# Tanh, new part and state in SBUF instead of PSUM in the closing halves of an attention GRU

**Trace summary.** How to read it: one execution, slowest core, us unless ns; L and a number is a source line. 1 busy time by engine, 2 the same in 40 slices (tenths; PEclk the granted TensorE clock), 3 DMA queues, 4 the chain that set the end, 5 groups by cost and what they waited for, 6 DMA issues and landing times.

```text
span 2159.9 us, 38648 instructions
## 1 busy us (share of the span) xinstructions
PE 2090.9 (97%) x10884; PEld 1744.2 (81%) x10884; DVE 1770.0 (82%) x5279; ACT 1282.5 (59%) x2235; POOL 1106.0 (51%) x947
## 2 busy tenths in 40 slices
PE   6889899999999999999999999999999999999998
PEld 6779899898777777777777777777777777777777
DVE  7989899898777777787777777777778777778777
ACT  1012222114777777777777777777777777777766
POOL 0013323234666666666566666666666666666654
PEclk9999999999999999999999999999999999999999
DMA  9999999998334234323423432342343234234220
GB/s 403 430 429 429 427 400 429 389 426 311 138 133 159 97 121 143 124 97 130 161 97 121 145 122 97 129 162 97 121 138 129 97 126 165 97 121 136 92 74 35
DMA packets 101197, 414.74 MB, mean 192 GB/s; under 512 B 5272, under 2 KB 53016, under 8 KB 79912
## 3 DMA queue, kind: packets, MB, share of 16 engines
q1 hardware_dynamic: 101160, 414.31, 50.0%
HBM read 412.95 MB, written 1.34 MB: 192 GB/s over the span
## 4 chain that ended last, share of the span: by engine, by line
PE 87%; DVE 5%; DMA 5%; issue 2%; ACT 1%; POOL 0%; DVEq 0%; SPq 0%; POOLq 0%; ACTq 0%
PE h_ps L563 6%; PE xg_ps L601 5%; DMA pair_buf<-in_pair_a 5%; PE xg_ps L603 4%; PE xg_ps L602 4%; PE r_ps L611 4%; PE r_ps L607 4%; PE u_ps L611 4%; PE r_ps L603 4%; PE u_ps L608 4%; PE r_ps L601 4%; PE u_ps L607 4%; PE u_ps L602 4%; PE r_ps L602 4%; PE u_ps L601 4%; PE hg_ps L608 4%
## 5 line engine op out<-in xcount | busy, mean ns | idle before, releaser
L428 POOL TENSOR_TENSOR x_lo<-pair_buf,x_hi 128x512 fp32r<-128x512 f32 (+1 forms) x394 | 497.2, 1262 | 613.6 <-ACT x_hi L881 613.6
L471 POOL TENSOR_TENSOR ua<-u,att_all 128x512 f32<-128x512 f32 (+1 forms) x399 | 500.8, 1255 | 44.0 <-ACT u L872 41.5
L863 ACT ACTIVATE xg_ps<-xg_ps,w_nat 128x512 f32<-128x512 f32 (+1 forms) x399 | 258.1, 647 | 363.4 <-PE xg_ps L603 363.3
L1103 DVE SCALAR_TENSOR_TENSOR keep<-ua,h_ps 128x512 f32<-128x512 f32 (+1 forms) x398 | 266.1, 669 | 230.8 <-POOL ua L471 228.5
L872 ACT ACTIVATE u<-u_ps,gate_bias 128x512 f32<-128x512 f32 (+1 forms) x423 | 282.4, 668 | 99.0 <-PE u_ps L611 97.5
L1124 DVE TENSOR_TENSOR h_lo<-h_ps,h_hi 128x512 fp32r<-128x512 f32 (+1 forms) x397 | 267.6, 674 | 82.6 <-ACT h_hi L877 78.2
L867 ACT ACTIVATE r<-r_ps,gate_bias 128x512 f32<-128x512 f32 (+1 forms) x423 | 281.9, 666 | 82.6 <-PE r_ps L611 64.0
L1119 DVE SCALAR_TENSOR_TENSOR xg_ps<-hg_ps,w_nat,r 128x512 f32<-128x512 f32 (+1 forms) x399 | 291.3, 730 | 2.6 <-issue 1.2
L1113 DVE TENSOR_TENSOR h_ps<-xg_ps,keep 128x512 f32<-128x512 f32 (+1 forms) x396 | 269.8, 681 | 13.5
L1108 DVE TENSOR_TENSOR xg_ps<-ua,xg_ps 128x512 f32<-128x512 f32 (+1 forms) x399 | 267.7, 671 | 6.8 <-ACT xg_ps L863 6.5
L1054 DVE CUSTOM_DVE_ANT_0 prod_junk<-h_ps,pair_buf 128x128 f32<-128x128 f32 x800 | 236.8, 353 | 25.8 <-PE h_ps L563 24.5
(11 more groups left out here) (112 smaller groups left out, 4343.9 us busy)
## 6 DMA issues: line engine op xcount, KB each, us to landing
pair_buf<-in_pair_a SPq DMA_DIRECT2D x40, 2560.0 KB, 17.4
att_all<-att_dram SPq DMA_DIRECT2D x76, 1280.0 KB, 8.0
pair_buf<-in_pair_b SPq DMA_DIRECT2D x30, 2560.0 KB, 12.8
pair_buf<-in_pair_b SPq DMA_DIRECT2D x40, 1280.0 KB, 9.5
pair_buf<-in_pair_a SPq DMA_DIRECT2D x38, 640.0 KB, 5.2
pair_buf<-in_pair_a SPq DMA_DIRECT2D x36, 512.0 KB, 4.7
pair_buf<-in_pair_b SPq DMA_DIRECT2D x10, 1536.0 KB, 10.1
pair_buf<-in_pair_b SPq DMA_DIRECT2D x10, 1024.0 KB, 12.1
```

The costliest lines, as they stand in the source:

```text
L428: nc.gpsimd.tensor_tensor(x_lo[s][:, cols], x[:, cols], x_hi[s][:, cols].bitcast(F32), ALU.subtract)\
L471: nc.gpsimd.tensor_tensor(ua_sb[q][:, cols], u_sb[q][:, cols], att_bc[g][:, c, since(g, t) % TC, cols], ALU.mult)\
```

**Timings so far.**

- median of three runs: 2158.88 us
- profiled execution, its span: 2161.71 us, 2159.9 us
- busy TensorE, VectorE, ScalarE, GpSimd: 97%, 82%, 59%, 51% of the span
- closing halves, 128x256: VectorE reset product L1119: 28, mean 482 ns
- VectorE keep L1103, state L1113 into h_ps, into h_fin: mean 420, 432, 424 ns
- VectorE low part L1124, new part L1108: mean 424, 429 ns
- GpSimd ua L471, x_lo L428: mean 731, 739 ns
- from 2045 us on: TensorE's weight loads for xg_ps waited for L1119: 12.2 us in 29 waits

**Task.**

```python
aw = jnp.einsum('bti,hi->bth', targets, W_w) + W_b
att = jax.nn.softmax(jnp.sum(aw * history_states, -1, keepdims=True), axis=1)
xu, xr, xg = (jnp.einsum('bth,oh->bto', history_states, w) + b for w, b in ...)
def step(h, xs):
    xu_t, xr_t, xg_t, a_t = xs
    u = sigmoid(xu_t + h @ hu_w.T + hu_b) * a_t
    r = sigmoid(xr_t + h @ hr_w.T + hr_b)
    g = tanh(xg_t + r * (h @ hg_w.T + hg_b))
    return (1.0 - u) * h + u * g, None
h, _ = jax.lax.scan(step, h0, xs)
out = jnp.concatenate([h, targets[:, 0]], axis=-1) @ ln2_w.T + ln2_b
```

**Change tried.** In the closing halves the tanh writes `g_end`, a tile in SBUF (the space of a tile that is no longer used), in place of the bank `xg_ps`. The new part is made in place there, and the state is written to `h_end`, the SBUF tile `h_fin[1]`, in place of the bank `h_ps[1]`. The high and low part of the state, the next keep (from the third half on) and the closing matmuls read it there. So new part, state, low part and keep have both inputs in SBUF; the reset product still reads and writes PSUM. Number, order and waits of the instructions stay.

```diff
+        g_end = attT_lo[:, 0, :]
+        h_end = h_fin[1]
...
-            def round_state(g, cols, made):
+            def round_state(g, cols, made, h=None):
                 act.wait_ge(h_done, made)
-                nc.scalar.activation(h_hi[g][:, cols], h_ps[g][:, cols], ACT.Copy).then_inc(hh_done, 1)
+                nc.scalar.activation(h_hi[g][:, cols], (h if h is not None else h_ps[g])[:, cols], ACT.Copy).then_inc(hh_done, 1)
...
-                    candidate(n - 1, q, xg_ps[q], SIDE[1 - q])
+                    candidate(n - 1, q, g_end, SIDE[1 - q])
...
-                    round_state(1, SIDE[1 - q], n - 1 - MAIN + 2)
+                    round_state(1, SIDE[1 - q], n - 1 - MAIN + 2, h_end)
...
-            candidate(ENDS - 1, 0, xg_ps[0], SIDE[1])
+            candidate(ENDS - 1, 0, g_end, SIDE[1])
...
-            def new_part(n, q, cols):
+            def new_part(n, q, cols, new=None):
+                new = new if new is not None else xg_ps[q]
                 dve.wait_ge(g_done, n + 1)
-                nc.vector.tensor_tensor(xg_ps[q][:, cols], ua_sb[q][:, cols], xg_ps[q][:, cols], ALU.mult)\
-                    .then_inc(ug_done, 1)
-
-            def state(n, q, dst, cols):
+                nc.vector.tensor_tensor(new[:, cols], ua_sb[q][:, cols], new[:, cols], ALU.mult).then_inc(ug_done, 1)
+
+            def state(n, q, dst, cols, new=None):
+                new = new if new is not None else xg_ps[q]
                 dve.wait_ge(ug_done, n - (MAIN - 1))
-                nc.vector.tensor_tensor(dst[:, cols], xg_ps[q][:, cols], keep_sb[q][:, cols], ALU.subtract)\
+                nc.vector.tensor_tensor(dst[:, cols], new[:, cols], keep_sb[q][:, cols], ALU.subtract)\
                     .then_inc(h_done, 1)
...
-            def low_state(g, cols, rounded):
+            def low_state(g, cols, rounded, h=None):
+                h = h if h is not None else h_ps[g]
                 dve.wait_ge(hh_done, rounded)
-                nc.vector.tensor_tensor(h_lo[g][:, cols], h_ps[g][:, cols], h_hi[g][:, cols].bitcast(F32),
+                nc.vector.tensor_tensor(h_lo[g][:, cols], h[:, cols], h_hi[g][:, cols].bitcast(F32),
                                         ALU.subtract).then_inc(hl_done, 1)
...
-                    low_state(1, SIDE[1 - q], n - 1)
-                keep_part(n, 1 - q, h_ps[1], SIDE[q], n - MAIN)
-                new_part(n, 1 - q, SIDE[q])
-                state(n, 1 - q, h_fin[1] if e >= 2 * SOLO - 2 else h_ps[1], SIDE[q])
+                    low_state(1, SIDE[1 - q], n - 1, h_end)
+                keep_part(n, 1 - q, h_end if e > 1 else h_ps[1], SIDE[q], n - MAIN)
+                new_part(n, 1 - q, SIDE[q], g_end)
+                state(n, 1 - q, h_end, SIDE[q], g_end)
```

**Outcome.** Run time stayed within half a per cent, up by 0.26%.

The changed kernel took 2165.17 us (median of 8 runs, 2163.76 to 2166.63), the kernel before 2159.09 us beside it: the medians lie 6.1 us apart. The ratio is put at 1.0026 with an interval of 1.0017 to 1.0035, which is 3.7 to 7.6 us slower. The profiled executions took 2163.78 us with a span of 2162.0 us, and 2161.71 us with a span of 2159.9 us.

What follows compares the result with a forecast made beforehand. It took VectorE's and GpSimd's mutual exclusion to bound the last 28 halves: 0.7 to 0.97 us more each, times 28, 20 to 27 us, somewhat less if partial; forecast 2178 us, range 2163 to 2187 us.

Steps and rivals of the forecast that it cites:

- the four VectorE operations get two SBUF inputs: In the closing halves low part, keep, new part and state, each with an input in PSUM before, read only SBUF.
- such an operation and a GpSimd operation reading SBUF exclude each other: In the closing halves, VectorE operations with two SBUF inputs and GpSimd's two 0.74 us products cannot overlap; 0.77 for slower.
- the small direct terms: Per closing half: tanh 27 ns shorter loop cost, claimed as gain, less 13 ns for new part and state; 14 ns net.
- the step that took the half's length as the sum of the six operations expected to exclude each other: Closing half: 4 x 0.42 + 2 x 0.74 = 3.2 us against 2.48 us, only the reset product free to overlap.
- The second count of 3.45 us: Length of a closing half if GpSimd's x_lo also gets in ahead of keep; 0.97 us over 2.48 us.
- a partial exclusion: In the closing halves VectorE and GpSimd exclude each other only partly; loss somewhat less than 20 to 27 us.

**Why the prediction had the direction right and the size wrong.**

The prediction was 2178 us, a loss of 19 us; measured were 2165.17 us against 2159.09 us.

**Main cause: the low part of the state stands behind GpSimd's ua product.** With the state in SBUF the low part reads two SBUF tiles, and so does ua (the product of update gate and attention). Begun inside ua, the low part ends 0.28 us after ua's end, however early it began. The last matmul of the reset gate needs it, ScalarE then does the reset sigmoid, the rounding of x and the update sigmoid in that order, and the next ua needs the last of these: a loop of 2.72 to 2.75 us per half where the old loop (reset product, candidate matmuls, tanh, new part, state) took 2.48 us. From the first to the last reset product of the closing halves that makes 74.16 us for 68.43 us, and the kernel went from 2159.09 to 2165.17 us. With only the state put back into PSUM the stretch took 69.06 us (the kernel 2161.27 us, ratio to the kernel before 1.0003, 0.9993 to 1.0013); with x_lo (the low part of x) done by a memset, so that nothing but the low part of the state is held up, still 74.25 us.

**Right: that the four VectorE operations get two SBUF inputs, and that such an operation and a GpSimd operation reading SBUF exclude each other.** Keep went from 420 to 850 ns and the low part from 424 to 623 ns, x_lo from 739 to 903 ns. It is no partial slowing: in every half where the two met, the VectorE operation that came second ended 0.27 to 0.29 us after GpSimd's, whether it had begun 0.26 or 0.45 us into it. With a memset in x_lo's place keep took 413 ns, and the low part, whose end ran beside the memset, still ended 0.28 us after ua. The Trainium skill, page "SBUF — State Buffer", section "Who interferes with whom", states that a VectorE instruction with two SBUF inputs contends with a GpSimd instruction that reads SBUF and not with one that only writes; the traces agree (keep 850 ns beside x_lo; the low part lost nothing to the memset, its 0.28 us behind ua being the same as without one). The Trainium skill, same page, section "Terms", calls the lock exclusive and held for the full instruction; here the held operation lost less than its own length, since it needed 0.28 us and not 0.42 us after the other's end. That a fixed part of it passes during the wait would explain this, but no run tests it.

**Right: the small direct terms.** A net 14 ns per half was forecast, the tanh's 27 ns less a little on VectorE. With the state back in PSUM and the tanh in SBUF the half is 2.51 us, 23 ns more. In the changed kernel itself the tanh is off the binding loop: with tanh and new part back in PSUM the kernel still took 2164.87 us.

**Wrong: the step that took the half's length as the sum of the six operations expected to exclude each other, 4 x 0.42 us on VectorE + 2 x 0.74 us on GpSimd = 3.2 us, and from it 20 us.** (The second count of 3.45 us, with x_lo ahead of keep, gives no terms and cannot be redone.) Three things were wrong in it.
1. Whole durations were laid end to end. A held VectorE operation needs only 0.28 us after the other's end, of its 0.42 us, and x_lo behind the low part loses 0.16 us. In the mean the low part grew by 0.20 us and keep by 0.43 us.
2. New part and state were counted among those that collide. They run in the 1.1 us in which GpSimd waits for the update gate, and took 415 and 425 ns.
3. The period was taken as the occupancy of one shared resource. It is set by a loop over four engines, the one through ua and the low part, which the prediction does not name. Much of the longer keep is hidden in the time in which VectorE had waited for the tanh: the new part came 0.28 us after the tanh's end (2116.95 against 2116.67 us), where it came 0.03 us after it before. So a half grew by 0.26 us in the middle of the stretch, 0.21 us in the mean of all 27, and not by 0.7 to 0.97 us.

That 2165.17 us still lies in the range of 2163 to 2187 us is luck: the one reason that the prediction gives for less than 20 us is a partial exclusion. The exclusion was not partial; the loss stayed small for the three reasons above.

The new loop had slack before: the low part ended at 2117.28 us, 0.26 us ahead of the reset matmul that reads it (2117.54 us), so it could be seen in the timeline but did not bind.

**A theory of the study that fell.** After the two traces keep behind x_lo looked like the cause, since the new part waits for keep. With x_lo's reading taken away keep returned to 413 ns and the time stayed at 2165.86 us. With the low part's first input in a bank, so that keep alone is held up, the kernel took 2161.66 us (ratio 1.0010, 1.0000 to 1.0019) and a half about 2.61 us. The two do not add up: the low part alone costs as much as both. In the changed kernel they are close to a tie: the reset sigmoid starts 0.47 us after the low part's end, as in the runs where the low part is held and keep is not, but the tanh would have let it start only about 0.05 us sooner.

**What to carry to other kernels.**

Where GpSimd reads SBUF tiles beside VectorE, keep one input in PSUM for each two-input VectorE operation that falls into GpSimd's time; in this kernel the bank as a place for the state was worth 6 us in a stretch of 70, and moving tiles to SBUF gained next to nothing, as VectorE's 128x256 operations with two inputs take 413 to 432 ns either way when nothing holds them (the reset product, which stays in PSUM, 482 ns). To price such a collision, do not add whole durations: lay the operations into the timeline, let a held VectorE operation end a set time after GpSimd's (here 0.28 us), and follow each held result around its own loop to see which loop becomes the longest. And removing one held operation may give back nothing while another closes a loop of the same length.

**What the runs showed of the hardware that was not expected.**

- A VectorE operation of 128x256 with two SBUF inputs that starts inside a GpSimd operation reading SBUF ends 0.28 us after that one's end: low part behind ua (2115.88 to 2116.16 us), keep behind x_lo (2116.75 to 2117.03 us), and, in the run where keep reads its state from a bank, the new part behind x_lo.
- GpSimd's 128x256 subtraction x_lo lengthened from 739 to 903 ns where the held low part got in ahead of it, less than the 0.43 us that keep lost behind x_lo; a GpSimd memset of the same shape took 310 ns.
- ScalarE took 475 ns for the tanh into SBUF and 448 ns into PSUM, and 415 ns to round from SBUF and 383 ns from PSUM; VectorE's writes to SBUF were not slower (the state 432 ns from and into PSUM, 425 ns from and into SBUF; the new part 429 and 415 ns).
